# Layer norms of a two-level transformer tower: the division by the deviation moved into the transposing matmul

**Profile.** One profiled execution on the slowest core, in us unless ns is written; L12 is line 12 of the kernel. 1 busy time (PEld: TensorE's weight loads), 2 busy tenths in 40 slices (PEclk: granted clock), 3 DMA queues, 4 the chain that ended last, 5 costly groups with the idle time before them and its releaser, 6 DMA issues.

```text
span 135.7 us, 3048 instructions; the slowest of 8 cores (133.1 to 135.7 us)
## 1 busy us (share of the span) xinstructions
PE 124.1 (91%) x1177; PEld 106.7 (79%) x1177; DVE 71.1 (52%) x195; ACT 44.2 (33%) x122; POOL 29.7 (22%) x47
## 2 busy tenths in 40 slices
PE   6799688999999999799999899989979999999970
PEld 6697466897898876579889779858759899998970
DVE  0003472600672658658673848878828587651512
ACT  3001821466261140211000125365234366524310
POOL 8301300100100000141910810041160016335201
PEclk9999999999999999999999999999999999999997
DMA  3999999999999999999999741494000100000000
GB/s 61 213 267 273 327 311 309 299 328 320 312 296 319 322 257 241 246 260 420 300 283 323 278 164 53 137 369 162 27 0 13 54 5 0 0 5 0 0 5 22
DMA packets 7583, 25.72 MB, mean 190 GB/s; under 512 B 1365, under 2 KB 2601, under 8 KB 6289
## 3 DMA queue, kind: packets, MB, share of 16 engines
q1 hardware_dynamic: 7280, 25.25, 60.5%
q10 hardware_dynamic: 290, 0.28, 0.7%
HBM read 24.79 MB, written 0.07 MB: 183 GB/s over the span
## 4 chain that ended last, share of the span: by engine, by line
PE 69%; DVE 9%; DMA 7%; issue 6%; SPq 3%; POOL 2%; ACT 1%; POOLq 0%; DVEq 0%; ACTq 0%
PE f_bank L576 6%; PE f_bank L715 6%; PE f_bank L1002 6%; PE f_bank L977 5%; PE f_bank L563 4%; DMA scratch<-in_patches 4%; PE a_bank L563 3%; DMA w<-w 3%; SPq L445 3%; DVE h L1396 3%; PE a_bank L733 3%; PE a_bank L682 3%; POOL rstd L484 2%; PE a_bank L604 2%; PE f_bank L675 2%
## 5 line engine op out<-in xcount | busy, mean ns | idle before, releaser
L484 POOL TENSOR_TENSOR rstd<-var_eps,minus_half 72x1 f32<-72x1 f32 x14 | 8.0, 574 | 90.1 <-DVE var_eps L1289 81.5
L977 PE MATMUL f_bank<-x,w 128*128 128x72 f32 x128 | 21.5, 260 | 0.2 <-ACT x L1220 0.2
L977 PEld LDWEIGHTS f_bank<-x,w 128*128 128x128 f32 x128 | 19.0, 191 | 1.4 <-issue 0.8
L576 PE MATMUL f_bank<-zeros 128*128 128x128 f32 x118 | 17.1, 298 | 1.3 <-DVE zeros L1324 1.1
L576 PEld LDWEIGHTS f_bank<-zeros 128*128 128x128 f32 x118 | 15.9, 209 | 2.5 <-DVE zeros L1324 1.1
L1002 PE MATMUL f_bank<-w,hid 128*72 128x128 f32 x96 | 17.6, 274 | 0.0
L1232 ACT ACTIVATE hid<-f_bank,bias 128x72 f32<-128x72 f32 x32 | 10.2, 319 | 14.8 <-PE f_bank L977 14.6
L715 PEld LDWEIGHTS f_bank<-xt,w 128*128 128x128 f32 x72 | 9.8, 191 | 1.1
L1287 DVE BATCH_NORM_STATS2 stats<-a_bank 72x6 f32<-72x256 f32 x4 | 1.7, 428 | 16.1 <-PE a_bank L682 7.6
L1002 PEld LDWEIGHTS f_bank<-w,hid 128*72 128x72 f32 x96 | 10.1, 145 | 0.0
L715 PE MATMUL f_bank<-xt,w 128*128 128x72 f32 x72 | 9.5, 268 | 0.0
(11 more groups left out here) (241 smaller groups left out, 247.2 us busy)
## 6 DMA issues: line engine op xcount, KB each, us to landing
w<-in_weights SPq DMA_DIRECT2D x10, 1024.0 KB, 21.0
w<-in_weights SPq DMA_DIRECT2D x6, 768.0 KB, 22.6
w<-in_weights SPq DMA_DIRECT2D x8, 512.0 KB, 18.6
w<-in_weights SPq DMA_DIRECT2D x12, 256.0 KB, 17.4
w<-in_residuals SPq DMA_DIRECT2D x5, 288.0 KB
w<-w SPq DMA_DIRECT2D x18, 36.0 KB
scratch<-in_patches ACTq DMA_DIRECT2D x1, 216.0 KB, 5.4
kc<-in_constants SPq DMA_DIRECT2D x1, 211.0 KB, 9.8
```

Of the source, the lines that this page charges most:

```text
L484: nc.gpsimd.tensor_tensor(rstd[:, n:n + 1], var_eps[:, n:n + 1], minus_half[:], ALU.pow).then_inc(rstd_ready, 1)
L576: nc.tensor.matmul(o[:, 0:P], zeros[:], zeros[:], start=True, stop=True)
L977: product = nc.tensor.matmul(up_place(j), weight(f"e{e}_up", k, FF, slice(P * j, P * (j + 1))), x1[:, k], start=k == 0, stop=k == C - 1)
```

**Timings so far.**

| | before |
|---|---|
| median of 3 runs (lowest to highest) | 137.6 us (137.07 to 137.8) |
| the profiled execution: time, span of its slowest core | 137.83 us, 135.7 us |
| PE, PEld busy | 124.1 us (91%), 106.7 us (79%) |
| DVE, ACT, POOL busy | 71.1 us (52%), 44.2 us (33%), 29.7 us (22%) |
| chain that ended last | PE 69%, DVE 9%, DMA 7%, issue 6%, SPq 3%, POOL 2%, ACT 1% |
| L484, POOL, the power of -1/2, 72x1, x14 | 574 ns each |
| L1115, ACT, `z` from `centred`, 72x128, x5 | 401 ns each |
| L1300, DVE, `z` from `centred`, 72x128, x5 | 282 ns each |
| L1541, DVE, `z` of an encoder layer, 72x256, x4 | 408 ns each |
| L591, PE, transpose of `z`, 72x72, x5 and x5 | 277 and 258 ns each |

**Reference program.**

```python
def _layernorm(x, axis=-1, eps=1e-05):
    m = jnp.mean(x, axis=axis, keepdims=True)
    v = jnp.var(x, axis=axis, keepdims=True)
    return (x - m) / jnp.sqrt(v + eps)

h = tok(x)                          # patches @ W1, silu, @ W2
h = h + attn0(_layernorm(h))        # x: its own norm (g1, be1), linear attention, norm (g2, be2), 256 -> 1024 -> 256, gelu
h = h + moe(_layernorm(h))          # 2 shared and 16 routed experts, softmax router, top 4
h = h + attn1(_layernorm(h))        # attention over 16 heads
h = h + encoders(_layernorm(h))     # below

def encoders(x):                    # 4 encoder layers on the same x, gates keep the best 2 of 4 by token mean
    def layer(x, ...):
        q, k, v = split(x @ iw.T + ib)
        o = softmax(q @ k.T / sqrt(16)) @ v
        x = _layernorm(x + o @ ow.T + ob, n1w, n1b)
        ff = relu(x @ l1w.T + l1b) @ l2w.T + l2b
        return _layernorm(x + ff, n2w, n2b)
    return sum(gate[e] * layer(x, e) for e in range(4))
```

**Modification.**

`z` no longer stands between the deviation and the transposes. VectorE multiplies the identity by the reciprocal deviations, a 72x72 diagonal called `scaling`, and an ordinary matmul of `centred` with `scaling` gives the scaled transpose. In the norms between the stages the residual's copy to `h` now stands between centring and the diagonal. In the encoder layers VectorE centres the rows in an instruction of its own, before the deviation is there. GpSimd still needs `z` in five places; ScalarE makes it there in one instruction for all 256 features, once after the last norm between the stages and once for each encoder layer, behind `affine1`. VectorE also waits at its start for the load of the identity.

```diff
@@ -205,6 +205,7 @@
         var_eps = sb("var_eps", [T, 2])
         minus_half = sb("minus_half", [T, 1])
         rstd = sb("rstd", [T, 2])
+        scaling = sb("scaling", [T, T])
 
         xt = sb("xt", [P, C, T])
         hid = sb("hid", [P, FB, T])
@@ -315,7 +316,8 @@
         zeros_set, row_zero = sem("zeros_set"), sem("row_zero")
         first_row_zero, first_row_set = sem("first_row_zero"), sem("first_row_set")
 
-        norm_centred, norm_ready, norm_ready_act = sem("norm_centred"), sem("norm_ready"), sem("norm_ready_act")
+        norm_centred, scaling_ready, x_normed = sem("norm_centred"), sem("scaling_ready"), sem("x_normed")
+        attn_centred, z1_normed = sem("attn_centred"), sem("z1_normed")
         norm_t_full, norm_t_ready = sem("norm_t_full"), sem("norm_t_ready")
         sum_full = sem("sum_full")
         up_full, hid_ready = sem("up_full"), sem("hid_ready")
@@ -517,14 +519,13 @@
             nc.gpsimd.tensor_tensor(bias1, bias1, bias2, ALU.add).then_inc(bias1_ready, 1)
             root()
 
-            pool.wait_ge(norm_ready, 5)
-            pool.wait_ge(norm_ready_act, 5)
+            pool.wait_ge(x_normed, 1)
             for e in range(EXPERTS):
                 nc.gpsimd.tensor_tensor(x_ob[:, e], z[:], out_b[:, e], ALU.add).then_inc(x_ob_ready, 1)
 
             def residual1(e):
 
-                pool.wait_ge(z1_ready, e + 1)
+                pool.wait_ge(z1_normed, e + 1)
                 nc.gpsimd.tensor_tensor(x1_b[e % 2], z[:], gain1[:, e], ALU.mult).then_inc(x1_gained, 1)
                 pool.wait_ge(x1_gained, e + 1)
                 pool.wait_ge(bias1_ready, 1)
@@ -586,10 +587,10 @@
 
             def norm_transposed():
 
+                t.more(scaling_ready)
                 for c in range(C):
-                    t.more([norm_ready, norm_ready_act][c])
-                    nc.tensor.transpose([a_bank[1], a_bank[3]][c][:, 0:T], z[:, P * c:P * (c + 1)], ident(tokens, T)
-                                        ).then_inc(norm_t_full, 1)
+                    nc.tensor.matmul([a_bank[1], a_bank[3]][c][:, 0:T], centred[:, P * c:P * (c + 1)], scaling[:],
+                                     start=True, stop=True).then_inc(norm_t_full, 1)
 
             total = a_bank[2][0:T, 0:D]
 
@@ -959,7 +960,10 @@
                 if e + 1 < EXPERTS:
                     pe.wait_ge(p_t_ready, 2 * (e + 1) + 1)
                 pe.wait_ge(z1_ready, e + 1)
-                transpose_tokens(a_bank[0], z).then_inc(z1_t_full, 1)
+                for c in range(C):
+                    last = nc.tensor.matmul(a_bank[0][:, T * c:T * (c + 1)], centred[:, P * c:P * (c + 1)], scaling[:],
+                                            start=True, stop=True)
+                last.then_inc(z1_t_full, 1)
 
             def up_down(e, j, d=None, i=None):
 
@@ -1109,15 +1113,9 @@
             def features(o, c):
                 return o[:, T * c:T * (c + 1)]
 
-            def scale_chunk():
-                t.more(norm_centred)
-                act_e.wait_ge(rstd_ready, rstd_of_norm[t.n[norm_centred.name] - 1])
-                a.activation(z[:, P:], centred[:, P:], ACT.Identity, scale=rstd[:, 0:1]).then_inc(norm_ready_act, 1)
-
             def norm_taken(g=None, b=None):
 
 
-                scale_chunk()
                 t.more(norm_t_full)
                 if g:
                     a.activation(xt[:, 0], features(a_bank[1], 0), ACT.Identity, scale=bc(g, 0), bias=bc(b, 0)
@@ -1185,6 +1182,9 @@
 
 
             norm_taken()
+            act_e.wait_ge(norm_centred, 5)
+            act_e.wait_ge(rstd_ready, rstd_of_norm[4])
+            a.activation(z[:], centred[:], ACT.Identity, scale=rstd[:, 0:1]).then_inc(x_normed, 1)
 
             def queries(e):
                 act_e.wait_ge(eq_full, e + 1)
@@ -1219,6 +1219,15 @@
                 for c in range(C):
                     a.activation(x1[:, c], features(a_bank[0], c), ACT.Identity, scale=bc(f"e{e}_g1", c),
                                  bias=bc(f"e{e}_be1", c)).then_inc(x1_ready, 1)
+
+            def normalised(e):
+                act_e.wait_ge(attn_centred, e + 1)
+                act_e.wait_ge(rstd_ready, rstd_of_attn[e])
+                if e:
+                    act_e.wait_ge(x1_b_ready, e)
+                else:
+                    act_e.wait_ge(x_ob_ready, EXPERTS)
+                a.activation(z[:], centred[:], ACT.Identity, scale=rstd[:, 0:1]).then_inc(z1_normed, 1)
 
             def copy_v(e):
                 act_e.wait_ge(ev_full, e)
@@ -1244,6 +1253,7 @@
             probs_t(1)
             copy_v(2)
             affine1(0)
+            normalised(0)
             for e in range(EXPERTS):
                 n = e + 1
                 relu(e, 0)
@@ -1269,6 +1279,7 @@
                 relu(e, 7)
                 if n < EXPERTS:
                     affine1(n)
+                    normalised(n)
 
         @block.vector
         def _(dve):
@@ -1288,16 +1299,15 @@
                 step(v.bn_aggr(mv[:, n], stats[:]))
                 v.tensor_scalar(var_eps[:, n:n + 1], mv[:, n, 1:2], LN_EPS, None, ALU.add).then_inc(var_ready, 1)
 
-            def normalised(src, dst):
-                t.more(rstd_ready)
-                return v.tensor_scalar(dst, src, mv[:, 0, 0:1], rstd[:, 0:1], ALU.subtract, ALU.mult)
-
-            def norm(src):
+            def centre(src):
 
                 v.tensor_scalar(centred[:], src, mv[:, 0, 0:1], None, ALU.subtract).then_inc(norm_centred, 1)
+
+            def scale():
+
                 t.more(norm_centred)
                 t.more(rstd_ready)
-                v.tensor_scalar(z[:, 0:P], centred[:, 0:P], rstd[:, 0:1], None, ALU.mult).then_inc(norm_ready, 1)
+                v.tensor_scalar(scaling[:], ident(tokens, T), rstd[:, 0:1], None, ALU.mult).then_inc(scaling_ready, 1)
 
             def norm_taken(g=None, b=None):
 
@@ -1322,6 +1332,7 @@
 
             total = a_bank[2][0:T, 0:D]
             v.memset(zeros[:], 0.0).then_inc(zeros_set, 1)
+            dve.wait_ge(ident_dma, 16)
 
             t.more(sum_full)
             step(v.bn_stats(stats[:], total))
@@ -1329,9 +1340,10 @@
             v.tensor_scalar(var_eps[:, 0:1], mv[:, 0, 1:2], 1 + LN_EPS, LN_EPS ** 2, ALU.mult, ALU.add
                             ).then_inc(var_ready, 1)
             v.tensor_scalar(var_eps[:, 1:2], mv[:, 0, 1:2], LN_EPS, None, ALU.add).then_inc(var_ready, 1)
-            norm(total)
+            centre(total)
             v.tensor_copy(h[:], total)
             dve.wait_ge(bias_dma, 16)
+            scale()
             norm_taken("g1", "be1")
             t.more(rstd_ready)
             v.tensor_scalar(xa[:], total, mv[:, 0, 0:1], rstd[:, 1:2], ALU.subtract, ALU.mult).then_inc(residual_ready, 1)
@@ -1399,7 +1413,8 @@
 
             dve.wait_ge(residual_ready, 4)
             variance(h[:])
-            norm(h[:])
+            centre(h[:])
+            scale()
             t.more(norm_t_full, C)
             v.tensor_copy(x_first[:, 1].rearrange("p (b t) -> p b t", b=2),
                           a_bank[3][:, 0:FIRST].unsqueeze(1).to_broadcast([P, 2, FIRST])).then_inc(norm_t_ready, 1)
@@ -1533,12 +1549,16 @@
                 v.tensor_tensor(attn_sum, a_bank[0][0:T, 0:D], x_ob[:, n], ALU.add).then_inc(attn_taken, 1)
                 dve.wait_ge(attn_taken, n + 1)
                 variance(attn_sum)
+                if n:
+                    dve.wait_ge(z1_normed, n)
+                else:
+                    dve.wait_ge(x_normed, 1)
+                v.tensor_scalar(centred[:], attn_sum, mv[:, 0, 0:1], None, ALU.subtract).then_inc(attn_centred, 1)
 
             def attn_normalised(n):
                 dve.wait_ge(rstd_ready, rstd_of_attn[n])
-                if n:
-                    dve.wait_ge(x1_b_ready, n)
-                v.tensor_scalar(z[:], attn_sum, mv[:, 0, 0:1], rstd[:, 0:1], ALU.subtract, ALU.mult).then_inc(z1_ready, 1)
+                dve.wait_ge(attn_centred, n + 1)
+                v.tensor_scalar(scaling[:], ident(tokens, T), rstd[:, 0:1], None, ALU.mult).then_inc(z1_ready, 1)
 
             def ffn_norm(e):
 
```

**After the run.** The kernel now needs 1.5% more time.

| | before | after |
|---|---|---|
| median of 4 runs (lowest to highest) | 137.33 us (136.74 to 137.8) | 139.52 us (139.37 to 140.12) |
| ratio after / before | | 1.015 (1.0104 to 1.0196) |
| the profiled execution: time, span of its slowest core | 137.83 us, 135.7 us | 140.12 us, 138.1 us |
| mean span of the eight cores | 134.6 us | 136.8 us |

A forecast was written before the change was run, and what follows sets the result against it. The prediction took the five norms between stages to lie on the path with nothing beside them. Norms 0.6 us, layers 1 and 2 0.4, last layer 0.1 to 0.2, less slack: 138.6 us, range 137.5 to 139.3.

The forecast's parts named there:

- That nothing hides what is added at a norm: At the five norms between stages: nothing else is left to do, so each loses about 0.12 us, 0.6 us in all.
- The step on VectorE: At each norm between stages: scaling 72 columns instead of 128 takes about 0.23 us instead of 0.28, 0.055 us less.
- Two matmuls end about 0.18 us later than two transposes: TensorE at each norm: a transpose is one record, a matmul two; four records take 0.40 us, hence 0.18 us later.
- Layers 1 and 2 of the encoder: Transposes there stand in a TensorE that never waits, so each layer costs 0.2 us more, 0.4 us together.
- Layer 0's hides behind the load of the values: Encoder layer 0: the extra transpose records hide behind the load of the values and so add no time.
- Layer 3: Last encoder layer: scaling falling from 0.41 to 0.23 us pays for extra records; late residual rows cost 0.1 to 0.2 us.

**Why the prediction was wrong.**

The forecast was 138.6 us, slower by 1.0 to 1.2 us. The time was 139.52 us, above the range (137.5 to 139.3). The direction was right, and so was the mechanism at the norms between the stages and in layers 1 and 2 of the encoder, with too small a price; layer 0 was forecast wrong, and layer 3 came out near its number for another reason.

**The main cause.** A float32 transpose of 128 features of 72 tokens is one TensorE record, the ordinary float32 matmul by a diagonal is two, and each of those is longer (0.11 us of TensorE's time for 0.06). With the transposes put back and all the rest of the change kept (so that the rows are not divided by the deviation), the kernel took 137.26 us beside 137.52 for the kernel before (ratio 0.996, 0.990 to 1.003). With the kernel before changed only so that it transposes by a matmul with the identity, it took 140.61 us (ratio 1.0215, 1.013 to 1.030). The change itself has the ratio 1.015: it pays the price of the matmul form, 2.7 us in the sum over the stages of that second run, and gets some of it back from shorter steps.

**That nothing hides what is added at a norm: held.** In a norm between the stages nothing that the next stage waits for runs beside the chain of deviation, scaling, transposes and copy, and what is added there is added to the time. With the matmul by the identity at these five norms alone the kernel took 139.02 us beside 137.52, and the five norms' stage was 1.4 us longer.

**The step on VectorE: held, a little smaller than thought.** The forecast was 0.055 us less for 72 columns in place of 128. The diagonal takes 0.25 us and the scaling it replaces 0.28, so 0.03 us. The residual's copy, which the change puts ahead of the diagonal, did no harm: the diagonal starts 0.10 us after the deviation, as the scaling did. Taking ScalarE's half of the scaling away brought another 0.04 us where the transposes were kept, since the second transpose no longer waits for it.

**"Two matmuls end about 0.18 us later than two transposes": this step failed, by its size.** It was taken from four matmul records in a steady stream, 0.40 us, that is 0.10 us for each further record (0.20 for two, so 0.18 was already low), and so it let a transpose's record cost as much as a matmul's. It costs less. From TensorE's first record to the copy of the second half it was 0.42 us before and 0.70 us after, 0.28 us more (0.25 at the first norm), in every core. So a norm lost 0.24 us net and not 0.12, 0.6 us more for the five. The records of the matmul have a weight load of 0.19 us against 0.14 for the transpose, and follow one another after 0.11 us against 0.06. By these spacings four matmul records take 0.44 us and two transposes 0.12, and the difference of 0.32 is what lies between a pair of matmuls (0.70 us to the copy) and a pair of transposes that waits for nothing (0.38). With each transpose of the kernel before issued twice, four records again, the copy came after 0.51 us: of the 0.32 us 0.13 is the number of records and 0.19 that they are a matmul's. In the Trainium skill, the page "TensorE: Matmul & The Clock Gate", section "Terms", gives the transpose mode as 4 times faster for float32. The spacing comes near it: one transpose's load follows the other after 0.06 us (75.37 and 75.43) and one matmul's first load the other's after 0.21 us (76.39 and 76.60), 3.5 times. The time to the copy, which contains the latency of the first record, is only 1.8 times as long (0.70 against 0.38). "Perfetto Trace Analysis" of the same Trainium skill, section "Transposes", says to use a transpose for a logical transpose and not a standard matmul; the two runs above agree with it and put a price on it, 2 to 3 us in 137.

**Layers 1 and 2 of the encoder: held in kind, small in size.** TensorE never waits there, before or after; each layer cost 0.27 us where 0.2 was forecast. With each transpose issued twice these layers took 0.13 us more each, so here too the two more records are about half of the price and their length the rest.

**"Layer 0's hides behind the load of the values": failed.** That layer became 0.23 us longer. Its end is set by three paths that nearly tie: TensorE, VectorE's long row of small instructions, and the transfers that replicate the value rows, for which ScalarE's last copy of these rows waits. Where no transfer is waited for, the stage took 12.04 us before (seven of eight cores) and 12.27 us after (six of eight), and that is the 0.23. The matmul form alone gives more than that: 12.33 us with the matmul by the identity in norms and layers, 12.04 with it at the norms alone. But with the transposes put back in the changed kernel the one core that waited for no transfer still took 12.20. By these numbers either path alone would have lengthened the layer, and they overlap; how the 0.23 us divides between them was not isolated. The transfers held up one core before (1.20 us) and two after (0.51 and 0.61 us), 0.17 us in the mean both times.

**Layer 3: the sum nearly held, for another reason.** The forecast was nothing for the transposes and 0.1 to 0.2 us for residual rows that come late from ScalarE and GpSimd; measured was 0.21. But the late rows cost nothing: with the transposes put back and the rows just as late (done 0.16 us before TensorE takes them, 0.15 in the changed kernel and 1.71 before the change) the stage was 0.12 us shorter than before. In the changed kernel GpSimd ends them at 128.15 and TensorE takes them at 128.30, no later behind its own matmuls than before. The 0.21 us is 0.32 for the matmul form (measured with the matmul by the identity) less what the shorter step saves (the 0.12 measured with the transposes put back).

**A wait that was not in the forecast.** VectorE waits for the replicated value rows ahead of layer 0's norm, in two of eight cores (0.74 and 0.45 us), which makes the stage 0.17 us longer in the mean. In the kernel before no core waited. The wait came in the three kernels that only lengthen the transposes (matmul by the identity at all nine places, at five, and each transpose twice) as well, 0.08 to 0.25 us in the mean, and not with the transposes put back in the changed kernel. Why the transfers do not move with the rest was not tried.

The pieces: 1.18 for the norms, 0.54 for layers 1 and 2, 0.21 for layer 3, 0.23 for layer 0 and 0.17 for the wait are 2.3 us; the mean span grew by 2.2 us and the median by 2.2 us.

**What to carry to other kernels.**

Folding a scaling into a transpose turns the transpose into an ordinary matmul, and in float32 the transpose was the cheaper instruction here (0.06 us of TensorE's time against 0.22 for the two records of a matmul of the same shape). So compare the whole stretch from the first record to the engine that reads the result (here 0.42 and 0.70 us) with what the scaling step really saves (here 0.03 us, since a 72x72 diagonal is hardly cheaper to make than 72x128 scaled values). Take the price of a transpose from rows of transposes and not from rows of matmuls: the forecast counted both at 0.10 us a record, and missed by 0.10 us at each norm and 0.07 us in each of layers 1 and 2.

**What the runs showed beyond that.**

Further float32 transposes of 72 columns are cheap but not free: two more at each of nine places cost 0.09 to 0.13 us in each, and the kernel took 138.92 us beside 137.62. And VectorE's instructions can be longer while GpSimd works. In the row of small selections in layer 0 of the changed kernel the second comparison took 0.57 us beside a GpSimd addition. Core 3, timeline:

```profile
95.53 0.74 POOL L532 TENSOR_TENSOR w<-w 72x256 f32<-72x256 f32 x1
95.72 0.57 DVE L1325 TENSOR_SCALAR pick<-lg,top 72x4 f32<-72x4 f32 x1
```

In the kernel before GpSimd was done by then, and the same instruction:

```profile
93.53 0.23 DVE L1315 TENSOR_SCALAR pick<-lg,top 72x4 f32<-72x4 f32 x1
```

The late `z` moves GpSimd's work beside these instructions. All eight cores of the changed kernel show 0.57 to 0.58 us, and in all cores of the other kernels, where GpSimd does nothing at that point, it is 0.22 to 0.23. That GpSimd is the cause was not tested, and its being busy is not enough: VectorE's copy of `xt` behind the last norm, beside GpSimd's additions for its whole length, took 0.46 us in the kernel before, 0.86 us with the matmul by the identity and 0.38 us with each transpose issued twice.
